# Another order of units in a Winograd convolution on eight cores: both pairs of half 0 ahead of those of half 1

## The chip, the cores and the metric

The kernel runs on the eight NeuronCores of one Trainium2 chip, one image of the batch to each core. The cores do the same work and exchange nothing. The time is device microseconds (us) of the slowest core. Engines are named as in the profile: PE is TensorE, DVE is VectorE, ACT is ScalarE, POOL is GpSimd, SP is SyncE.

## The reference, cut to what matters

```python
# x: (8, 256, 80, 80) f32; W0: (256, 256, 3, 3); lora_A: (8, 256 * 9); lora_B: (256, 8)
def conv(x, w):                     # 3 x 3, stride 1, padding 1
    return conv_general_dilated(x, w, (1, 1), ((1, 1), (1, 1)))

def gn(v, G=32, eps=1e-5):          # group norm: 32 groups of 8 channels, over all pixels
    g = v.reshape(B, G, C // G, H, W)
    m, s = mean(g, (2, 3, 4)), var(g, (2, 3, 4))
    return ((g - m) / sqrt(s + eps)).reshape(v.shape)

z = gn(x)
out = x + conv(z, W0) + 2.0 * einsum("or,brhw->bohw", lora_B, conv(z, lora_A.reshape(8, 256, 3, 3)))
```

The low-rank branch is linear, so it is merged into the filter: W0 + 2 lora_B lora_A.

## The kernel before, in words

**Tiling.** 256 channels are two blocks `c` of 128 partitions; the output has two blocks `co`. The image of 80 rows lies in SBUF in two halves of 40 rows, `xs[:, half, c]`, with a halo row on either side. Along the rows the convolution is done by Winograd's scheme with tiles of four output rows and six points, so that 10 tiles x 80 columns are 800 columns of one half, in two groups `g` of 400. Along the columns the three taps `kw` stay, as shifted reads. The points are 0 and infinity (`ENDS`), plus and minus 0.75 (`PAIR_A`), plus and minus 1.5 (`PAIR_B`).

**Units.** A unit is a half with a pair of points, six in all, in the order of the list `UNITS` (L67). For each unit and block `c`, DVE makes the transformed rows `t_rows` (`start_transform` L871 writes `common`, `end_transform` L889 to L899 writes `t_rows`); ACT rounds them to f16 (`round_hi`, L533) and DVE computes what the rounding lost (`round_lo`, L910). For units 4 and 5 the first step is ACT's (`scale_near`, L518) and an accumulating DMA from POOL's queue (`add_far`, L441). Filters go the same way, point by point: ACT's `round_w` (L500) and DVE's `lo_w` (L847); the filters of `PAIR_B` are made by DVE in three `filter_step`s (L712).

**Products.** A unit has four products (two points x two blocks `co`), each of them 36 matmuls of 128 x 128 by 400 columns: six passes of weights and rows (hi x hi, hi x lo for both blocks, then lo x hi for both), three taps, two groups. ACT copies each product from PSUM to a slot of `prod` (`evacuate`, L577 and L579), which frees its banks for the same product of the next unit. The last unit's products are added to the output by DVE from PSUM (L1063, L1073).

**Outputs.** The output is formed in place in `xs`, so additions to a half begin when all transforms of that half have been made. `add_pair` (L925 to L940) mixes the two points of a pair into sums and differences and adds them to the four output rows of each tile; `add_plane` (L972) adds the planes of the end points to rows 0 and 3. `add_half_pair` (L958 to L967) does the same as `add_pair` for one block `co`. The semaphore `y_done` counts the additions, and the constants `Y_A0` and so on say how many are done at which point. SP stores a half and block when its additions are complete (L365); the last block goes in three pieces (L381).

**The front.** Ahead of the units the filter is merged: PE multiplies lora_A and lora_B into eight PSUM banks (`DELTA_ORDER`, `DELTA_BANK`, L1102) and DVE adds bank after bank to the filter in `MERGE_ORDER` (`merge`, L695). The banks are those into which the first unit's products go, so PE waits for `merged` before them. `take_w_scale` (L825 to L841) is a chain of small DVE steps from the sums of squares to the weight scale, which ACT's first weight rounding (L605, L608) waits for.

**First two units.** These are made block by block and group by group as their data arrives. `FRONT` lists them as (unit, block): (1, 0), (0, 0), (0, 1), (1, 1), and PE multiplies them in that order. After (1, 0) the partial products of unit 1 leave PSUM so that unit 0 can use the banks: ACT's `save_part` (L551), four of them, called in `amid_stats` between the two statistics passes (L458, L463) of the second block's last quarter. PE waits for each before the product of (0, 0) that goes into its banks. What (1, 1) gives later goes to `spare` (`copy_rest`, L567) and is added to the saved part by a DMA of POOL (`add_rest`, L435).

**What sets the order.** Each engine works through its own list in the order in which the code calls it; semaphores hold it at the waits. The lists around the change are `amid_stats` and the unit part of `act`, and in `dve` the lines from the first `merge` to the loop over `s`, which takes units in turn.

Of the kernel before, what the change touches and what calls it, by code (L numbers as in the profile page):

```python
# [39 lines left out]
MERGE_ORDER = ((0, 0), (0, 1), (0, 3), (0, 4), (1, 3), (1, 4), (0, 2), (1, 0), (1, 1), (1, 2))  # L40
# [26 lines left out]
UNITS = [(1, ENDS), (0, ENDS), (0, PAIR_A), (1, PAIR_A), (0, PAIR_B), (1, PAIR_B)]  # L67
UNIT_SLOTS = ((2, 3), (4, 5), (0, 1), (0, 1), (4, 5))
# [50 lines left out]
Y_A0 = Y_PAIR  # L119
Y_ENDS_0 = Y_A0 + 2  # L120
Y_A1 = Y_ENDS_0 + Y_PAIR
Y_ENDS_1 = Y_A1 + 2
Y_B0 = Y_ENDS_1 + NC * TILE_ROWS


def build(nc, x, w0t, lora_t, out):
# [3 lines left out]
    with ExitStack() as ctx:  # L130
# [205 lines left out]
        def _(sp):  # L336
# [32 lines left out]

            for c in range(NC):  # L370
                sp.wait_ge(y_done, Y_ENDS_1 + TILE_ROWS * (c + 1))
                store(0, c)

            sp.wait_ge(y_done, Y_B0 + 2 * TILE_ROWS)
# [4 lines left out]
            for g, (t0, t1, _) in enumerate(LAST_GROUPS):  # L379
                sp.wait_ge(y_done, Y_B0 + TILE_ROWS * (PRODS + 1 + g))  # L380
                sp.dma_start(last_out[:, t0:t1, :], last_rows[:, t0:t1, :]).then_inc(stored, 16)  # L381
# [69 lines left out]
        def _(act):  # L451
# [38 lines left out]
            def round_w(n):  # L490
                if n < FOLDED:

                    act.wait_ge(merged, (2, 4, 9, 6)[n])
# [126 lines left out]
            def amid_stats():  # L620
                save_part(0)
                save_part(1)
                round_hi(0, 0, 1)
                save_part(2)
                save_part(3)
# [19 lines left out]
            for n in range(FOLDED, FOLDED + 2 * NC):  # L645
                round_w(n)
            copy_rest(0)
            round_hi(2, 0)
# [6 lines left out]
            evacuate(2, *PRODUCTS[0])  # L655
# [4 lines left out]
            for k, co in PRODUCTS[1:]:  # L660
                evacuate(2, k, co)
# [5 lines left out]
            act.wait_ge(y_done, Y_A0)  # L667
# [5 lines left out]
            act.wait_ge(y_done, Y_ENDS_0)  # L673
# [4 lines left out]
        def _(dve):  # L678
# [238 lines left out]
            def add_pair(s, y_before):  # L917
# [13 lines left out]
                if y_before is None:  # L931

                    dve.wait_ge(t_ready, done(4 + half, NC - 1))
                else:
                    dve.wait_ge(y_done, y_before)
# [48 lines left out]
            end_transform(1, 0, 0, 1)  # L984
            start_transform(1, 0, 1)
            take_w_scale()
            for n in range(3, 6):
                merge(n)
# [11 lines left out]
            take_pieces(1, range(4, 6))  # L1000
            round_lo(0, 0, 1)
            take_pieces(1, range(6, len(DVE_PIECES[1])))
            for n in range(2, FOLDED):
                lo_w(n)
            take_moments(1)
# [15 lines left out]
            for s in range(LAST):  # L1021
                if s + 2 < len(UNITS):
                    for c in range(NC):
                        round_lo(s + 2, c)
                if s + 3 < LAST:
                    for c in range(NC):
                        transform(s + 3, c)
                if s == 0:
                    for step in range(3):
                        filter_step(step)  # L1030
                if s == 1:
                    lo_w_pair(2)
                if s == 2:
                    add_pair(s, None)
                    dve.wait_ge(y_done, Y_A0)
                    for n in range(PRODS):
                        dve.wait_ge(rest_added[n], 16)
                    add_plane(0, 0, prod[:, :, UNIT_SLOTS[1][0], :])
                    add_plane(0, 3, prod[:, :, UNIT_SLOTS[1][1], :])
                    for c in range(NC):  # L1040
                        transform(LAST, c)
                if s == 3:
                    add_pair(s, None)
                    dve.wait_ge(y_done, Y_A1)
                    add_plane(1, 0, prod[:, :, UNIT_SLOTS[0][0], :])
                    add_plane(1, 3, prod[:, :, UNIT_SLOTS[0][1], :])
                if s == 4:
# [183 lines left out]
```

## Time and profile before

| | |
|---|---|
| time, median of 3 runs | 187.45 us (187.26 to 188.12) |
| profiled execution, its own time | 186.36 us |
| its span, core 0 (the slowest; the others 183.5 to 184.0) | 184.1 us |
| PE busy | 171.6 us, 93% of the span |
| DVE busy | 155.0 us, 84% |
| ACT busy | 95.5 us, 52% |
| POOL busy | 18.3 us, 10% |

All times are us from the first instruction of the profiled execution on core 0. A line of a timeline is the start, the time to the end of the last instruction in it, engine, line of code, operation, tiles and count; a bracket is idle time of the engine ahead of it with what ended it. Instructions of one engine overlap a little, so the time from start to start is shorter than the duration.

### The profile page before, as it was taken

The page shows a single profiled execution, that of the slowest core. Times are in us where ns is not written, and L with a number is a line of the kernel's source. Part 1 is how long each engine was busy: PE and PEld are TensorE (multiplying, and loading weights), DVE is VectorE, ACT ScalarE, POOL GpSimd, SP SyncE. Part 2 cuts the span into 40 slices and gives each one's busy share as a digit, 9 for nine tenths or more (in the row PEclk, how much of TensorE's full clock was granted, in tenths as well). Part 3 has the DMA queues.
Part 4 walks back from the last instruction along what each step waited for, and adds up shares of the span by engine and source line. Part 5 has one row for each costly group of instructions (what it writes and reads, how often), then busy time and mean ns, then how long its engine had stood idle before and what let it go on. Part 6 is the DMA issues. An engine that isn't in the chain of part 4 may idle for free.

```text
span 184.1 us, 2372 instructions; the slowest of 8 cores (183.5 to 184.1 us)
## 1 busy us (share of the span) xinstructions
PE 171.6 (93%) x932; PEld 96.9 (53%) x932; DVE 155.0 (84%) x200; ACT 95.5 (52%) x103; POOL 18.3 (10%) x54
## 2 busy tenths in 40 slices
PE   7199898997999999999999999999999999999980
PEld 4034443553555555555555555555555555555570
DVE  3045799999989999789992479999999999999992
ACT  3396899979869739945696086003670122000000
POOL 5000002000200500131070005100000000000000
PEclk9955555999999999999999999999999999999998
DMA  5999998000090394277129900992000000565637
GB/s 118 269 298 314 336 327 306 8 2 0 0 168 6 67 197 78 44 148 135 33 38 164 151 7 6 165 155 35 0 0 0 4 0 0 222 264 229 261 139 312
DMA packets 9514, 23.04 MB, mean 125 GB/s; under 512 B 520, under 2 KB 5648, under 8 KB 9104
## 3 DMA queue, kind: packets, MB, share of 16 engines
q0 software_dynamic: 6576, 7.28, 26.2%
q1 hardware_dynamic: 2928, 15.62, 24.5%
q8 instruction: 7, 0.11, 0.2%
q14 instruction: 3, 0.02, 0.0%
HBM read 9.07 MB, written 6.55 MB: 85 GB/s over the span
## 4 chain that ended last, share of the span: by engine, by line
DVE 50%; PE 16%; DMA 10%; issue 10%; ACT 10%; POOL 1%; DVEq 0%; SPq 0%; ACTq 0%; POOLq 0%
PE ps L1102 9%; PE ps L1120 7%; DMA common<-xs 7%; DVE xs L940 6%; DVE u L910 5%; DVE common L871 4%; DVE xs L1073 4%; ACT u L533 4%; DVE xs L967 4%; DVE xs L972 4%; DVE xs L1063 4%; DMA prod<-lora_dram 4%; DVE t_rows L899 3%; DVE t_rows L896 2%; DVE w_lo L847 2%
## 5 line engine op out<-in xcount | busy, mean ns | idle before, releaser
L1120 PE MATMUL ps<-u,w_hi 128*128 128x395 f16 (+3 forms) x588 | 104.4, 333 | 1.7 <-ACT prod L551 1.0
L1120 PEld LDWEIGHTS ps<-u,w_hi 128*128 128x128 f16 x588 | 57.6, 99 | 44.2 <-ACT prod L551 2.1
L1120 PE MATMUL ps<-u,w_lo 128*128 128x395 f16 (+3 forms) x294 | 53.6, 329 | 0.0
L1120 PEld LDWEIGHTS ps<-u,w_lo 128*128 128x128 f16 x294 | 28.6, 98 | 20.2
L910 DVE SCALAR_TENSOR_TENSOR u<-t_rows,row_scale,u 128x1600 f16<-128x1600 f32 (+1 forms) x15 | 23.0, 1547 | 2.7 <-ACT u L533 1.7
L579 ACT ACTIVATE prod<-ps,bias,evac_scale 128x800 f32<-128x800 f32 x12 | 11.6, 1014 | 22.7 <-DVE xs L940 13.5
L533 ACT ACTIVATE u<-t_rows,row_scale 128x1600 f16<-128x1600 f32 (+1 forms) x13 | 18.5, 1423 | 7.0 <-DVE t_rows L899 5.2
L1102 PE MATMUL ps<-prod 16*128 16x512 f32 (+1 forms) x20 | 16.1, 988 | 3.9 <-DMA prod<-lora_dram 3.9
L721 DVE BATCH_NORM_STATS2 stats<-xs 128x6 f32<-128x400 f32 x16 | 8.2, 564 | 9.7 <-DMA xs<-x_dram 9.7
L871 DVE SCALAR_TENSOR_TENSOR common<-xs 128x1600 f32<-128x1600 f32 (+2 forms) x13 | 15.3, 1179 | 0.2 <-ACT xs L488 0.2
L896 DVE SCALAR_TENSOR_TENSOR t_rows<-common 128x800 f32<-128x800 f32 x8 | 7.9, 989 | 7.7 <-DMA common<-xs 7.6
L1102 PEld LDWEIGHTS ps<-prod 16*128 16x128 f32 (+1 forms) x20 | 6.0, 316 | 12.2 <-issue 5.7
L488 ACT ACTIVATE xs<-xs,neg_mean 128x1600 f32<-128x1600 f32 (+4 forms) x7 | 10.7, 1541 | 3.0 <-DVE neg_mean L760 2.3
L577 ACT ACTIVATE prod<-ps,evac_scale 128x800 f32<-128x800 f32 x4 | 3.7, 928 | 15.7 <-PE ps L1120 15.7
L940 DVE SCALAR_TENSOR_TENSOR xs<-prod,xs 128x800 f32<-128x800 f32 x12 | 11.2, 985 | 0.0
L972 DVE TENSOR_TENSOR xs<-prod,xs 128x1600 f32<-128x1600 f32 x6 | 10.8, 1821 | 0.1
L1073 DVE SCALAR_TENSOR_TENSOR xs<-ps,evac_scale,xs 128x400 f32<-128x400 f32 (+2 forms) x20 | 9.3, 540 | 0.1
L441 POOL DMA_DIRECT2D common<-xs x4 | 6.8, 1832 | 23.4 <-ACT common L518 23.4
L889 DVE SCALAR_TENSOR_TENSOR t_rows<-xs,common 128x400 f32<-128x400 f32 (+2 forms) x9 | 8.1, 897 | 0.3
L1063 DVE SCALAR_TENSOR_TENSOR xs<-ps,evac_scale,xs 128x800 f32<-128x800 f32 x8 | 7.8, 1043 | 0.1
L899 DVE SCALAR_TENSOR_TENSOR t_rows<-common 128x800 f32<-128x800 f32 x8 | 7.9, 985 | 0.0
L847 DVE SCALAR_TENSOR_TENSOR w_lo<-w_full,w_scale,w_hi 128x768 f16<-128x768 f32 x8 | 7.7, 1012 | 0.0
(102 smaller groups left out, 124.1 us busy)
## 6 DMA issues: line engine op xcount, KB each, us to landing
xs<-x_dram SPq DMA_DIRECT2D x6, 800.0 KB, 14.6
out_dram<-xs SPq DMA_DIRECT2D x3, 1600.0 KB, 5.3
common<-xs POOLq DMA_DIRECT2D x4, 800.0 KB, 10.5
xs<-x_dram SPq DMA_DIRECT2D x4, 400.0 KB, 17.1
prod<-spare POOLq DMA_DIRECT2D x4, 400.0 KB, 4.1
w_full<-w0t_dram SPq DMA_DIRECT2D x2, 768.0 KB, 15.3
prod<-spare POOLq DMA_DIRECT2D x2, 768.0 KB, 7.9
out_dram<-xs SPq DMA_DIRECT2D x1, 800.0 KB, 3.6
```

Source lines behind the costliest of these rows:

```text
L533: nc.scalar.activation(flat(u[:, s % 2, c, 0, tiles_of(g)]), flat(t_rows[:, c, tiles_of(g)]), ACT.Identity, scale=row_scale[:, c:c + 1]).t ...
L579: nc.scalar.activation(dst, src, ACT.Identity, scale=evac_scale[:, j:j + 1], bias=bias[:, SHARE_OF[j], co:co + 1]).then_inc(prod_ready, 1)
L871: nc.vector.scalar_tensor_tensor(out=both_points(common[:, c, tiles], k), in0=two_rows(half, c, near, tiles, k), scalar=scalar, in1=two_ro ...
L896: nc.vector.scalar_tensor_tensor(out=t_rows[:, c, :, 0, :], in0=common[:, c, :, 0, :], scalar=p, in1=common[:, c, :, 1, :], op0=ALU.mult, ...
L899: nc.vector.scalar_tensor_tensor(out=t_rows[:, c, :, 1, :], in0=common[:, c, :, 0, :], scalar=-p, in1=common[:, c, :, 1, :], op0=ALU.mult, ...
L910: nc.vector.scalar_tensor_tensor(out=flat(u[:, s % 2, c, 1, tiles_of(g)]), in0=flat(t_rows[:, c, tiles_of(g)]), scalar=row_scale[:, c:c + ...
L940: nc.vector.scalar_tensor_tensor(out=y, in0=plane(part[:, co, :]), scalar=scalar, in1=y, op0=ALU.mult, op1=ALU.add).then_inc(y_done, 1)
L972: nc.vector.tensor_tensor(y, part.rearrange("p c (t w) -> p c t w", w=W), y, ALU.add).then_inc(y_done, 1)
L1063: nc.vector.scalar_tensor_tensor(out=y, in0=src, scalar=evac_scale[:, at + row:at + row + 1], in1=y, op0=ALU.mult, op1=ALU.add).then_inc(y ...
L1073: nc.vector.scalar_tensor_tensor(out=y, in0=src, scalar=evac_scale[:, at + row:at + row + 1], in1=y, op0=ALU.mult, op1=ALU.add).then_inc(y ...
L1102: nc.tensor.matmul(ps[:, DELTA_BANK[n], 0:cols], lora[0:rows, at:at + P], lora_bb[0:rows, 0:cols], start=True, stop=True).then_inc(delta_r ...
L1120: return nc.tensor.matmul(plane(ps[:, bank_of(k, co) + bank, 0:(t1 - t0) * W])[:, :, o0:o1], w[:, ci, UNITS[s][1][k], kw, co * P:(co + 1) ...
```

## The change

The units of half 0 come one behind the other: ends of half 1, ends of half 0, pair A and pair B of half 0, pair A and pair B of half 1. Slots of `prod`, the weight waits of PE (`W_BASE`) and the counts of `y_done` follow. In DVE's list the loop is written out; the end planes are added by the new function `add_ends`: those of half 0 ahead of unit 3's low parts, those of half 1 after the last transform. Half 0 is complete after its second pair, and both its stores go there. In ACT's list the four saves stand together, and one evacuation of unit 2 goes behind a weight rounding. In the front, the merges of (1, 3) and (1, 4) go ahead of `take_w_scale`, that of (0, 4) behind it, and then the start of a transform; one `round_lo` goes behind two weight parts.

```diff
-MERGE_ORDER = ((0, 0), (0, 1), (0, 3), (0, 4), (1, 3), (1, 4), (0, 2), (1, 0), (1, 1), (1, 2))
+MERGE_ORDER = ((0, 0), (0, 1), (0, 3), (1, 3), (1, 4), (0, 4), (0, 2), (1, 0), (1, 1), (1, 2))
...
-UNITS = [(1, ENDS), (0, ENDS), (0, PAIR_A), (1, PAIR_A), (0, PAIR_B), (1, PAIR_B)]
-UNIT_SLOTS = ((2, 3), (4, 5), (0, 1), (0, 1), (4, 5))
+UNITS = [(1, ENDS), (0, ENDS), (0, PAIR_A), (0, PAIR_B), (1, PAIR_A), (1, PAIR_B)]
+UNIT_SLOTS = ((2, 3), (4, 5), (0, 1), (4, 5), (0, 1))
+W_BASE = {2: 2 * NC, 3: 4 * NC}
...
+            sp.wait_ge(y_done, Y_B0)
             for c in range(NC):
-                sp.wait_ge(y_done, Y_ENDS_1 + TILE_ROWS * (c + 1))
                 store(0, c)
...
-                    act.wait_ge(merged, (2, 4, 9, 6)[n])
+                    act.wait_ge(merged, (2, 6, 9, 5)[n])
...
             def amid_stats():
-                save_part(0)
-                save_part(1)
+                for n in range(PRODS):
+                    save_part(n)
                 round_hi(0, 0, 1)
-                save_part(2)
-                save_part(3)
...
+            round_hi(2, 0)
             copy_rest(0)
-            round_hi(2, 0)
             copy_rest(1)
...
-            evacuate(2, *PRODUCTS[0])
             for c in range(NC):
                 scale_near(4, c)
             for n in range(FOLDED + 2 * NC, len(W_ORDER)):
                 round_w(n)
-            for k, co in PRODUCTS[1:]:
+            for k, co in PRODUCTS:
                 evacuate(2, k, co)
...
-            act.wait_ge(y_done, Y_A0)
+            act.wait_ge(y_done, Y_ENDS_0)
             for k, co in PRODUCTS:
                 evacuate(3, k, co)
...
             end_transform(1, 0, 0, 1)
+            merge(3)
+            merge(4)
+            take_w_scale()
+            merge(5)
             start_transform(1, 0, 1)
-            take_w_scale()
-            for n in range(3, 6):
-                merge(n)
             end_transform(1, 0, 1)
...
             round_lo(0, 0, 0)
-            take_pieces(1, range(4, 6))
-            round_lo(0, 0, 1)
-            take_pieces(1, range(6, len(DVE_PIECES[1])))
+            take_pieces(1, range(4, len(DVE_PIECES[1])))
             for n in range(2, FOLDED):
                 lo_w(n)
+            round_lo(0, 0, 1)
...
+            def add_ends(s):
+                half = UNITS[s][0]
+                dve.wait_ge(prod_ready, PRODS * (s + 1))
+                dve.wait_ge(t_ready, done(5 if half else 3, NC - 1))
                 if s == 1:
...
                     for n in range(PRODS):
                         dve.wait_ge(rest_added[n], 16)
...
+                add_plane(half, 0, prod[:, :, UNIT_SLOTS[s][0], :])
+                add_plane(half, 3, prod[:, :, UNIT_SLOTS[s][1], :])
+
+            round_unit(2)
+            for c in range(NC):
+                transform(3, c)
+            for step in range(3):
+                filter_step(step)
+            add_ends(1)
+            round_unit(3)
+            lo_w_pair(2)
+            for c in range(NC):
+                transform(4, c)
+            round_unit(4)
+            add_pair(2, Y_ENDS_0)
+            for c in range(NC):
+                transform(5, c)
+            add_ends(0)
+            round_unit(5)
+            add_pair(3, Y_A0)
+            dve.wait_ge(y_done, Y_B0)
+            for co in range(NC):
+                add_half_pair(4, co)
...
-                                pe.wait_ge(merged, ((5, 6, 3, 4), (7, 8, 9, 10))[g][n])
+                                pe.wait_ge(merged, ((4, 5, 3, 6), (7, 8, 9, 10))[g][n])
...
-                            if s % 2 == 0 and co + hl == 0:
+                            if s in W_BASE and co + hl == 0:
```

## Rows read from the trace of the kernel before

**Rows 1.** Table of stretches, core 0: busy us (count) by engine, PEclk, DMA share, GB/s.

```profile
26.00:29.23 3.23, 2.65 (x11) 1.47 (x11) 2.71 (x11) 3.01 (x4) 0.00 (x0) 0.50 0.98 334
...
43.12:48.63 5.51, 4.41 (x26) 2.12 (x25) 5.33 (x10) 5.51 (x7) 0.00 (x0) 1.00 0.00 0
48.63:81.16 32.53, 32.53 (x193) 18.79 (x192) 29.21 (x41) 25.98 (x27) 5.51 (x5) 1.00 0.52 95
81.16:105.56 24.40, 24.40 (x145) 14.10 (x144) 18.27 (x14) 13.26 (x12) 5.12 (x4) 1.00 0.73 104
...
154.36:178.90 24.54, 24.54 (x163) 15.31 (x161) 24.26 (x34) 0.93 (x1) 0.00 (x0) 1.00 0.48 201
```

**Rows 2.** Waits of PE: waited for, us in total, times, longest us.

```profile
PE ps L1120 <- ACT prod L551: 1.0, 1, 1.0
```

**Rows 3.** Timeline of ACT from 41 to 48 us.

```profile
41.79 1.75 ACT L551 ACTIVATE prod<-ps,evac_scale 128x800 f32<-128x800 f32 x2 [0.77 <-PE ps L1120]
43.42 0.96 ACT L533 ACTIVATE u<-t_rows,row_scale 128x800 f16<-128x800 f32 x1
44.28 1.74 ACT L551 ACTIVATE prod<-ps,evac_scale 128x800 f32<-128x800 f32 x2
45.90 1.64 ACT L463 ACTIVATE prod<-xs,stats 128x1600 bf16<-128x1600 f32 x1
```

**Rows 4.** Timeline of PE from 41 to 51 us.

```profile
43.12 1.18 PE L1120 MATMUL ps<-u,w_hi 128*128 128x400 f16 x6
45.26 3.53 PE L1120 MATMUL ps<-u,w_hi 128*128 128x400 f16 x18 [0.96 <-ACT prod L551]
48.63 2.20 PE L1120 MATMUL ps<-u,w_lo 128*128 128x400 f16 x12
```

**Rows 5.** Timelines of ACT and PE from 53 to 64 us.

```profile
53.38 0.63 ACT L540 ACTIVATE u<-t_rows,row_scale 128x400 f16<-128x400 f32 x1 [0.42 <-DVE row_scale L811]
...
58.17 0.96 ACT L533 ACTIVATE u<-t_rows,row_scale 128x800 f16<-128x800 f32 x1
...
56.76 4.23 PE L1120 MATMUL ps<-u,w_hi 128*128 128x400 f16 x24
```

**Rows 6.** Timelines of DVE, ACT and PE from 25 to 36 us; last line core 4.

```profile
28.15 1.35 DVE L695 SCALAR_TENSOR_TENSOR w_full<-ps,w_full 128x256 f32<-128x256 f32 x3
...
28.26 0.51 ACT L605 ACTIVATE w_hi<-w_full,w_scale 128x256 f16<-128x256 f32 x1 [0.22 <-DVE w_scale L841]
28.67 0.71 ACT L608 ACTIVATE w_hi<-w_full,w_scale 128x512 f16<-128x512 f32 x1
...
29.23 5.92 PE L1120 MATMUL ps<-u,w_hi 128*128 128x400 f16 x24 [0.57 <-DVE w_full L695]
...
29.46 4.71 PE L1120 MATMUL ps<-u,w_hi 128*128 128x400 f16 x24 [0.57 <-DVE w_full L695]
```

**Rows 7.** DVE: timeline from 93 to 128 us, and groups by line and shape.

```profile
94.01 3.67 DVE L910 SCALAR_TENSOR_TENSOR u<-t_rows,row_scale,u 128x1600 f16<-128x1600 f32 x2
...
108.98 3.80 DVE L847 SCALAR_TENSOR_TENSOR w_lo<-w_full,w_scale,w_hi 128x768 f16<-128x768 f32 x4
...
L972 DVE TENSOR_TENSOR xs<-prod,xs 128x1600 f32<-128x1600 f32 x6 | 10.8, 1821 | 0.1
```

**Rows 8.** Timelines of DVE and PE from 150 us to the end.

```profile
152.43 0.99 DVE L958 TENSOR_TENSOR prod<-prod 128x800 f32<-128x800 f32 x1
...
163.74 7.76 DVE L1063 SCALAR_TENSOR_TENSOR xs<-ps,evac_scale,xs 128x800 f32<-128x800 f32 x8
...
174.69 1.18 PE L1120 MATMUL ps<-u,w_lo 128*128 128x400 f16 x6
...
175.94 2.26 DVE L1073 SCALAR_TENSOR_TENSOR xs<-ps,evac_scale,xs 128x400 f32<-128x400 f32 x4
```

**Rows 9.** POOL: timeline from 75 to 115 us, and landing of its line L435.

```profile
84.88 0.86 POOL L435 DMA_DIRECT2D prod<-spare  x1 [2.81 <-ACT spare L567]
...
DMA to landing us min/median/max: 3.9/4.1/5.2
```

More of the change, by code:

```diff
@@ L118 @@
 Y_PAIR = 3 * NC + 1
[L119 to L123, printed above, removed]
+Y_ENDS_0 = 2
+Y_A0 = Y_ENDS_0 + Y_PAIR
+Y_ENDS_1 = Y_A0 + 2
+Y_B0 = Y_ENDS_1 + Y_PAIR
+Y_LAST = Y_B0 + NC * TILE_ROWS
 def build(nc, x, w0t, lora_t, out):
@@ L367, in store @@
                              ).then_inc(stored, 16)
+            sp.wait_ge(y_done, Y_B0)
             for c in range(NC):
-                sp.wait_ge(y_done, Y_ENDS_1 + TILE_ROWS * (c + 1))
                 store(0, c)
-            sp.wait_ge(y_done, Y_B0 + 2 * TILE_ROWS)
+            sp.wait_ge(y_done, Y_LAST + 2 * TILE_ROWS)
             store(1, 0)
@@ L379, in _ @@
             for g, (t0, t1, _) in enumerate(LAST_GROUPS):
-                sp.wait_ge(y_done, Y_B0 + TILE_ROWS * (PRODS + 1 + g))
+                sp.wait_ge(y_done, Y_LAST + TILE_ROWS * (PRODS + 1 + g))
                 sp.dma_start(last_out[:, t0:t1, :], last_rows[:, t0:t1, :]).then_inc(stored, 16)
@@ L671, in _ @@
                 round_hi(5, c)
-            act.wait_ge(y_done, Y_ENDS_0)
+            act.wait_ge(y_done, Y_A0)
             for k, co in products_of(4):
@@ L930, in add_pair @@
                                                op1=ALU.subtract).then_inc(mix_ready, 1)
[L931 to L935, printed above, removed]
+                dve.wait_ge(y_done, y_before)
                 def add_row(row, part, scalar):
@@ L1020, in _, with round_unit @@
             lo_w_pair(1)
[L1021 to L1030, printed above, removed]
+            def round_unit(s):
+                for c in range(NC):
+                    round_lo(s, c)
@@ L1031, in _ @@
+            def add_ends(s):
+                half = UNITS[s][0]
+                dve.wait_ge(prod_ready, PRODS * (s + 1))
+                dve.wait_ge(t_ready, done(5 if half else 3, NC - 1))
                 if s == 1:
[L1032 to L1035, printed above, removed]
                     for n in range(PRODS):
                         dve.wait_ge(rest_added[n], 16)
[L1038 to L1047, printed above, removed]
-                    dve.wait_ge(y_done, Y_ENDS_1)
-                    for co in range(NC):
-                        add_half_pair(s, co)
+                add_plane(half, 0, prod[:, :, UNIT_SLOTS[s][0], :])
+                add_plane(half, 3, prod[:, :, UNIT_SLOTS[s][1], :])
@@ new lines, in _ @@
+            round_unit(2)
[10 more added lines that the diff above has]
+            add_pair(2, Y_ENDS_0)
+            for c in range(NC):
+                transform(5, c)
+            add_ends(0)
+            round_unit(5)
+            add_pair(3, Y_A0)
@@ L1059, in _ @@
                         if row == 0 or n:
-                            dve.wait_ge(y_done, Y_B0 + (row + 1 if n else 0))
+                            dve.wait_ge(y_done, Y_LAST + (row + 1 if n else 0))
                         y = out_rows(1, co, row).rearrange("p (g t) w -> p g t w", g=NG)
@@ L1069, in _ @@
                         if n == 3:
-                            dve.wait_ge(y_done, Y_B0 + TILE_ROWS * 4)
+                            dve.wait_ge(y_done, Y_LAST + TILE_ROWS * 4)
                         for row in range(TILE_ROWS):
@@ L1188, in _ @@
                     if last_product:
-                        pe.wait_ge(y_done, Y_B0 + TILE_ROWS)
+                        pe.wait_ge(y_done, Y_LAST + TILE_ROWS)
                     split = final and co == 1
@@ L1196, in _ @@
                                 pe.wait_ge(lo_ready if hl else hi_ready, done(s, ci))
-                            if s % 2 == 0 and co + hl == 0:
-                                if w is w_hi:
-                                    pe.wait_ge(whi_ready, NC * s + NC * k + ci + 1)
-                                else:
-                                    pe.wait_ge(wlo_ready, NC * s + NC * k + ci + 1)
+                            if s in W_BASE and co + hl == 0:
+                                pe.wait_ge(whi_ready if w is w_hi else wlo_ready, W_BASE[s] + NC * k + ci + 1)
                             for kw in TAP_ORDER:
```

## The prediction, made before the changed kernel ran

> **What bounds the kernel now.** I read the views in this order: the table of stretches (who is busy when, at which granted clock), TensorE's waits and its timeline around each gap, then the timelines of ScalarE and VectorE around the moved steps, and last the end of the run. In the table [rows 1] the reader is to see that TensorE is busy for the whole of 48.63 to 81.16 us (32.53 of 32.53), of unit 2 (24.40 of 24.40 from 81.16) and of the last unit (24.54 of 24.54), all at granted clock 1.00, which is the 2.4 GHz level. Nothing that other engines do in those 130 us can shorten the run, because the products leave no gap. What is left is ahead of 48.63, where the stretch 43.12 to 48.63 has only 4.41 us of products in 5.51, and the tail behind the last product. So a change of the unit order by itself is worth nothing unless it changes the tail, and the edits to the front are worth what they take out of TensorE's gaps.
>
> **The part saves, where a gain is.** When the first half of unit 1 has been multiplied, ScalarE copies four partial results out of PSUM (L551), and the next unit's first four products reuse those banks, each behind one copy. The list of TensorE's waits puts 1.0 us to this copy, in one wait [rows 2]; the true loss is more. ScalarE now does two copies, then a rounding (L533, 43.42, 0.96 us), then two copies from 44.28 [rows 3]. TensorE starts the stage at 43.12, gets through two products, resumes at 45.26 and reaches the w_lo pass at 48.63 [rows 4]. The 24 products between need 24 x 0.169 = 4.07 us (0.169 is the spacing of the 12 products from 48.63 to the next pass at 50.66, 2.03/12), so the stage stalls 48.63 - 43.12 - 4.07 = 1.44 us. The change does all four copies first. From 41.79 to 43.42 two copies start, 0.815 us apart; then the third starts at 43.42 and the fourth at 44.24 in place of 45.09 (44.28 + 0.815). A copy lasts 0.93 (1.74 - 0.815), so it ends at 45.17 in place of 46.02, and the product behind it, with the same 0.06 us of signalling, moves as far: 0.86 us. I take 0.9 (the rounding slot that leaves is 0.86 from start to start, 0.96 as a busy time; these are the bounds). About 0.5 us of stall is left, since the copies are slower than the products.
>
> What is put late by it: the rounding of tile group 1 starts at about 45.05 and ends at 46.0, against 44.4. TensorE wants that tile only for its second group, at 50.66 less the gain [rows 4], which leaves 3.7 us. The second statistics pass of ScalarE still starts at 45.90 [rows 3], as the five instructions ahead of it are the same ones. VectorE's low part of that group goes behind the remaining statistics and two weight parts, ends near 48.1, and is wanted 12 products into the group, near 51.8. VectorE's moments then begin at the same time as before, so everything that depends on the second half's mean is as early as before, while TensorE comes about 1 us sooner. That is the next wait to check: TensorE reaches (0, 1) at 56.76, and its first tile half is there when ScalarE's 53.38 step ends at 54.01, its second group at 58.17 + 0.96 = 59.13 against a need at 56.76 + 36 x 0.169 = 62.9 [rows 5]. The margins are 2.7 and 3.7 us, so 1 us fits.
>
> **The merges, a small gain.** TensorE's first unit product starts at 29.23, after 0.57 us of waiting for VectorE's merge of bank 2 [rows 6]. The change moves the two merges that free banks 2 and 4 ahead of the weight-scale chain, and the transform's start behind it. The 0.98 us that the transform's start frees there holds the two merges; behind the chain one merge and the transform's start take what three merges took (28.15 to 29.42, 1.27 us; one is about 0.34, the start 0.93). So the weight scale stays where it is, give or take 0.05. The first product then waits only for the middle tap's weights, which ScalarE ends at 28.26 + 0.51 = 28.77 [rows 6]. Its second tap needs the two others, ready at 28.67 + 0.71 = 29.38; today that second tap runs at 29.23 + 0.33 = 29.57 (a product takes 0.33 us here: the granted clock is 0.50, the 1.2 GHz level [rows 1]). So the move is worth 29.57 - 29.42 = 0.15 us and not the 0.57 that the wait shows. At the low end it is 0 (on a core where ScalarE's copies, not TensorE, start the next stage); at the high end, if the clock rises sooner, see the third rival. I take 0.1.
>
> **Unit order, additions and stores, at nothing.** Number of products, tiles and additions is unchanged. Today unit 3 is the second half's pair A and needs no new weights; in the new order it is the first half's pair B and needs them a unit (24.4 us) sooner, and VectorE also does the end additions of half 0 ahead of that unit's low parts. Unit 3 starts at 105.56 [rows 1], so at 104.6 after the change. VectorE's queue: it is through the third filter step at 94.01, as before; then two plane additions, 2 x 1.82 = 3.64, to 97.7; two low parts, 3.67, to 101.3; four low weight parts, 3.80, to 105.1 [rows 7]. TensorE wants the first low part 6 products into the unit, 105.6, where it is there at 99.5; the first low weight part 24 products in, at 108.7, where it is there at 102.3. Margin about 6 us: the cover holds. ScalarE rounds those weights right behind its scale step as it does today, with the evacuation behind instead of ahead. Later units have more room, since their tiles are made a unit ahead. The additions to half 0 end near 146 (an estimate: the same instructions summed in the new order), and its two stores go then, amid unit 4.
>
> **The tail.** Today VectorE is late for the last unit: its half-pair additions run from 152.43 and the first final addition starts at 163.74, though its product was done at 154.36 + 36 x 0.169 = 160.5. By the last product it has nearly caught up: its first group's matmuls end at 175.87 (174.69 + 1.18) and VectorE's additions to it start at 175.94 [rows 8]. With the new order VectorE is free sooner by some 3.7 us (half a pair is 5.65 us, the two between 152.43 and 163.74), but the group it waits for comes from TensorE. So the tail after 175.87 stays about 8.2 us of a 184.1 us span, and the earlier stores are worth 0 to 0.07 us. I take 0.
>
> **The sum.** 0.9 + 0.1 + 0 + 0 = 1.0 us off a profiled execution of 186.36 us (span 184.1 and 2.26 around it): 185.4. The median of the runs shown is 187.45, 1.1 above the profiled one; taken off that, 186.45, and I say 186.4.
>
> **Rivals.** First, the gap moves: TensorE is early for the next unit and waits there for VectorE's moment chain, or the run-to-run spread (187.26 to 188.12) covers it. For it: the moment chain, worked out above, doesn't move. Against it: the 2.7 us margin. Time 187.4.
>
> Second, slower: VectorE's end additions of half 0 sit in its queue ahead of unit 3's low parts, and they wait for four accumulating DMAs of POOL (L435). Every us that the last of these lands after 94.0 is taken from the 6 us margin, so TensorE is stopped if it lands after about 100.1. Its issue stands at 84.88 and landings take 3.9 to 5.2 us [rows 9], so 90.1. For it to decide, POOL would have to be held up by VectorE: if the issue at 81.21 and the one at 84.88 had to wait for VectorE's first pause, which in the new order is the wait itself at 94.0, then two rounds of issue, landing and copy (0.86 + 5.2 + 1.0 each, less the last copy) give 94.0 + 13.1 = 107.1, 7 us late: 186.4 + 7 = 193.4. Against it: the row of 84.88 took 0.86 us amid VectorE's unbroken work. A sentence of the Trainium skill speaks for this rival: SBUF — State Buffer, section "SBUF: two separate sides", holds that while VectorE runs an operation in a two-port mode GpSimd can't write the descriptors of its DMAs, and that the DMA then waits for VectorE's end. [...]
>
> Third, faster still: the clock rises sooner. On core 0 the first 24 products took 5.92 us, part at the lower level; on core 4 they took 4.71 [rows 6]. If the earlier start brought every core to core 4's case, 1.2 us more would go: 185.2. Against it: the slowest of eight cores sets the time, and nothing in the move fixes when the level changes.
>
> That the change doesn't do what it says: the merges give 0.15 and not 0.57, which is in the sum.
>
> **How the numbers follow.** Forecast 186.4, chance 0.62, its own range 185.9 to 187.0; the gap moves, 187.4, 0.25; POOL's DMAs late, 193.4, 0.05; the clock sooner, 185.2, 0.08. The range reaches over the first rival with its spread and toward the third: 185.6 to 187.7. About 0.5%, 0.94 us, is what a measurement of this kernel can tell from no change; the limit is 186.5, just above the forecast, so of the 0.62 some 0.44 falls on the faster side: faster 0.44 + 0.08 = 0.52, same 0.18 + 0.25 = 0.43, slower 0.05.
>
> **What would show it.** Right: in the profile after, the w_lo pass of the first (0, 0) group starts 0.8 to 1.1 us sooner than 48.63 and TensorE has no wait from there to its last product; the first product starts near 28.8 with a wait of some 0.3 us behind it; the span falls as much as the w_lo pass moves. Wrong: a wait of TensorE at (0, 1) or at the start of unit 3, VectorE idle behind the filter steps for POOL's DMAs past 100 us, or a tail longer than 8.2 us after the last product's first group.

## The result and the profile after

Four runs of the changed kernel took 185.71 us (median; 185.54 to 186.12) against 187.35 us (187.14 to 188.12) of the kernel before: a ratio of 0.991, with a 95% interval of 0.9882 to 0.9939, so 1.1 to 2.2 us less. A second series beside other kernels (7 runs, e8 below) gave 0.9937, 0.9914 to 0.9960, so 0.8 to 1.6 us. The two overlap between 0.9914 and 0.9939. The forecast was 186.4, 1.0 us less. Five runs in a slower state of the chip (215 to 216 us), four of the kernel before and one of e12, are left out of all times and ratios here and below.

The table of stretches of the changed kernel, on its slowest core (core 5), for the stretches of [rows 1]; columns as there.

```profile
26.50:29.09 2.59, 2.34 (x12) 1.49 (x11) 2.39 (x11) 2.36 (x4) 0.00 (x0) 0.50 1.00 326
43.00:47.67 4.67, 4.42 (x26) 2.13 (x24) 4.67 (x8) 4.67 (x7) 0.00 (x0) 1.00 0.00 0
47.67:80.20 32.53, 32.53 (x193) 18.80 (x192) 30.00 (x43) 25.82 (x26) 5.54 (x5) 1.00 0.48 87
80.20:104.60 24.40, 24.40 (x145) 14.10 (x144) 24.26 (x19) 14.17 (x13) 5.13 (x4) 1.00 0.80 117
...
153.40:177.90 24.50, 24.50 (x163) 15.30 (x161) 20.81 (x29) 1.02 (x1) 0.00 (x0) 1.00 0.24 94
```

The stage of the part saves is down from 5.51 to 4.67 us with the same 4.4 us of products in it; the 130 us behind it have the same length and no gap, as before.

ScalarE and TensorE in that stage (timelines of core 5; compare [rows 3, 4]):

```profile
41.68 3.38 ACT L552 ACTIVATE prod<-ps,evac_scale 128x800 f32<-128x800 f32 x4 [0.39 <-PE ps L1121]
44.94 0.98 ACT L534 ACTIVATE u<-t_rows,row_scale 128x800 f16<-128x800 f32 x1
45.79 1.64 ACT L464 ACTIVATE prod<-xs,stats 128x1600 bf16<-128x1600 f32 x1
...
43.00 4.83 PE L1121 MATMUL ps<-u,w_hi 128*128 128x400 f16 x24
47.67 2.20 PE L1121 MATMUL ps<-u,w_lo 128*128 128x400 f16 x12
```

The four copies stand in a row, the rounding behind them, and the second statistics pass starts at 45.79 (45.90 before). 24 products take 4.67 us from start to start against 4.07 without a wait, so 0.60 us of stall is left of 1.44.

The front and the next unit (ScalarE and TensorE, timelines of core 5; compare [rows 5, 6]):

```profile
28.44 0.51 ACT L606 ACTIVATE w_hi<-w_full,w_scale 128x256 f16<-128x256 f32 x1 [0.23 <-DVE w_scale L839]
28.85 0.71 ACT L609 ACTIVATE w_hi<-w_full,w_scale 128x512 f16<-128x512 f32 x1
29.09 5.94 PE L1121 MATMUL ps<-u,w_hi 128*128 128x400 f16 x24 [0.25 <-ACT w_hi L606]
...
53.39 0.63 ACT L541 ACTIVATE u<-t_rows,row_scale 128x400 f16<-128x400 f32 x1 [0.41 <-DVE row_scale L809]
...
55.80 4.23 PE L1121 MATMUL ps<-u,w_hi 128*128 128x400 f16 x24
```

TensorE now waits 0.25 us for weights where it waited 0.57 for a merge; the last line has no bracket, so (0, 1) starts without a wait, 1.8 us behind the end of ScalarE's step at 54.02.

VectorE, TensorE and POOL around unit 3 (timelines of core 5, and POOL's lines L436 and L442 with their landings; compare [rows 7, 9]):

```profile
93.05 3.55 DVE L966 TENSOR_TENSOR xs<-prod,xs 128x1600 f32<-128x1600 f32 x2
96.52 3.67 DVE L908 SCALAR_TENSOR_TENSOR u<-t_rows,row_scale,u 128x1600 f16<-128x1600 f32 x2
100.11 3.80 DVE L845 SCALAR_TENSOR_TENSOR w_lo<-w_full,w_scale,w_hi 128x768 f16<-128x768 f32 x4
...
104.60 2.70 PE L1121 MATMUL ps<-u,w_hi 128*128 128x400 f16 x15
...
85.21 0.86 POOL L436 DMA_DIRECT2D prod<-spare  x1 [1.13 <-ACT spare L568]
DMA to landing us min/median/max: 3.9/4.8/6.5
...
L442 POOL DMA_DIRECT2D common<-xs x4: 1679/1832/1987, 91.3 to 112.4; - x4
```

The end additions start at 93.05 without a wait, since the last of POOL's four additions had landed by 85.21 + 6.5 = 91.7 at the latest; low parts and weights of unit 3 are ready before TensorE comes at 104.60.

The end (timelines of SP, VectorE and TensorE, core 5; compare [rows 8]):

```profile
146.21 23.88 SPq L366 DMA_DIRECT2D out_dram<-xs  x3
...
160.42 3.93 DVE L1064 SCALAR_TENSOR_TENSOR xs<-ps,evac_scale,xs 128x800 f32<-128x800 f32 x4
165.80 3.93 DVE L1064 SCALAR_TENSOR_TENSOR xs<-ps,evac_scale,xs 128x800 f32<-128x800 f32 x4 [1.46 <-PE ps L1121]
...
174.95 4.93 DVE L1074 SCALAR_TENSOR_TENSOR xs<-ps,evac_scale,xs 128x400 f32<-128x400 f32 x12 [0.79 <-PE ps L1121]
...
173.74 1.18 PE L1121 MATMUL ps<-u,w_lo 128*128 128x400 f16 x6
```

Half 0 is stored from 146.21. VectorE starts the final additions at 160.42 in place of 163.74 and then waits for TensorE twice. From the end of the last product's first group (174.92) to VectorE's last addition it takes as long as before, 4.96 us against 4.99; to the end of the span it takes 8.55 us against 8.23, because the stretch behind the last addition was 3.59 us on this core against 3.24.

**Why one pair of profiles doesn't give the size.** The spans of the slowest cores, 184.1 and 183.5 us, differ by only 0.6. Each core's run can be cut at three rows of its timeline: the start of the norm product (L1107, L1108 after), the start of the w_lo pass of (0, 0), and the end of VectorE's last addition. On these two cores the pieces are 26.34 + 22.29 + 132.23 and 26.52 + 21.15 + 132.21: 1.14 us less in the middle, where the change is, 0.2 more ahead of it, where nothing was changed, and 0.35 more from the last addition to the end (over all eight cores that piece is 3.22 to 3.69 us before and 3.13 to 3.59 after, so the change did not lengthen it). The start of the norm product lay between 25.2 and 28.0 us over all cores of all kernels run here, as the first loads landed. So below the middle piece is compared, over eight cores, and the times for the sum.

### The profile page after: what moved, and what is told of

The parts are those of the page before. It is cut to its first block, busy times and chain, and to the rows that moved or that the text cites. A ratio compares the mean times of both kernels' runs of the same rounds, so it can differ in the third digit from the quotient of the medians.

```text
span 183.5 us, 2374 instructions; the slowest of 8 cores (182.0 to 183.5 us)
## 1 busy us (share of the span) xinstructions
PE 171.8 (94%) x932; PEld 96.9 (53%) x932; DVE 155.1 (85%) x200; ACT 95.5 (52%) x103; POOL 18.4 (10%) x54
## 3 DMA queue, kind: packets, MB, share of 16 engines
q0 software_dynamic: 6576, 7.28, 26.2%
q1 hardware_dynamic: 2928, 15.62, 25.2%
## 4 chain that ended last, share of the span: by engine, by line
PE 87%; DMA 4%; DVE 3%; ACT 2%; issue 1%; SPq 0%; POOL 0%; DVEq 0%; POOLq 0%
PE ps L1121 78%; PE ps L1103 9%; DMA prod<-lora_dram 4%; DVE xs L1074 2%; ACT prod L552 2%; PE ps L1089 1%; PE ps L1108 0%; POOL prod L388 0%; ACT w_hi L606 0%; SPq L355 0%; DVEq L131 0%; SPq L356 0%; DVE lora_bound L827 0%; DVE w_inverse L837 0%; DVE w_bound L831 0%
## 5 line engine op out<-in xcount | busy, mean ns | idle before, releaser
L442 POOL DMA_DIRECT2D common<-xs x4 | 6.8, 1832 | 21.5 <-ACT common L519 21.5
```

## The experiments

Each of the twelve was timed in 6 to 12 runs beside 11 to 26 of the kernel before on the same chip. The three series (e1 to e4, e5 to e8, e9 to e12) ran on three chips, so times compare within a series, and ratios across. In this table "to w_lo" runs from the norm product to the w_lo pass of (1, 0), "stage" from the w_lo pass of (1, 0)'s second group to that of (0, 0) (so it is one w_lo pass, 2.03 us, longer than the 5.51 and 4.67 above), "middle" from the norm product to the latter, "rest" from there to the end of VectorE's last addition; least and most of the eight cores of one profile each.

| kernel | to w_lo | stage | middle | rest | time, us | ratio to before (95%) |
|---|---|---|---|---|---|---|
| before | 7.43-8.68 | 7.54-7.87 | 21.40-22.32 | 132.21-132.23 | 187.13 to 187.39 | 1 |
| changed, again (e8) | 7.33-8.53 | 6.70-7.22 | 20.64-21.33 | 132.21-132.22 | 186.11 | 0.9937 (0.9914-0.9960) |
| saves alone (e1) | 7.48-8.28 | 6.70-6.98 | 20.54-21.08 | 132.21-132.46 | 186.33 | 0.9947 (0.9928-0.9966) |
| merges alone (e2) | 7.41-8.52 | 7.54-8.02 | 21.49-22.16 | 132.21-132.22 | 186.86 | 0.9993 (0.9975-1.0012) |
| order alone (e3) | 7.86-9.02 | 7.54-7.55 | 21.50-22.67 | 132.21-132.22 | 186.96 | 0.9989 (0.9975-1.0003) |
| saves and merges (e4) | 7.48-8.62 | 6.69-7.06 | 20.64-21.42 | 132.21-132.40 | 185.84 | 0.9927 (0.9908-0.9947) |
| product order (e5) | 7.37-8.97 | 6.10-7.21 | 20.67-21.17 | 132.21-132.22 | 186.15 | 0.9935 (0.9912-0.9958) |
| e5, old unit order (e6) | 7.48-8.93 | 6.09-7.12 | 20.67-21.13 | 132.21-132.42 | 185.80 | 0.9927 (0.9901-0.9953) |
| low part's old place (e7) | 7.32-8.89 | 6.69-7.24 | 20.64-21.69 | 132.21-132.22 | 185.95 | 0.9933 (0.9909-0.9957) |
| e5 and early low part (e9) | 7.36-8.91 | 6.10-6.26 | 19.72-21.11 | 132.21-132.37 | 185.61 | 0.9910 (0.9883-0.9937) |
| e9, old unit order (e10) | 7.33-8.57 | 6.10-6.29 | 19.72-20.77 | 132.22-133.47 | 185.78 | 0.9930 (0.9904-0.9956) |
| early low part alone (e11) | 7.27-8.78 | 6.69-7.28 | 20.64-21.58 | 132.21-132.22 | 186.26 | 0.9939 (0.9916-0.9961) |
| e9, old merges (e12) | 7.55-9.00 | 6.09-6.10 | 19.75-21.20 | 132.21-132.25 | 185.74 | 0.9908 (0.9885-0.9932) |

**e1, the saves alone.** The kernel before with:

```diff
             def amid_stats():
-                save_part(0)
-                save_part(1)
+                for n in range(PRODS):
+                    save_part(n)
                 round_hi(0, 0, 1)
-                save_part(2)
-                save_part(3)
...
-            take_pieces(1, range(4, 6))
-            round_lo(0, 0, 1)
-            take_pieces(1, range(6, len(DVE_PIECES[1])))
+            take_pieces(1, range(4, len(DVE_PIECES[1])))
             for n in range(2, FOLDED):
                 lo_w(n)
+            round_lo(0, 0, 1)
```

> The kernel before with the four saves together and one low part moved behind two weight parts, nothing else. If the gain comes from the front (my theory) this alone gives most of it: 0.85 us below the kernel before, and in the trace the w_hi stage of the first (0, 0) group, 5.51 us from start to start before, takes 4.67. If the unit order with its earlier additions and stores is what paid (the rival), this gives the same 0.85 us in that stage but less than 0.9 of the 1.6 us measured, and the order alone gives the rest.

Measured: 0.9947, 1.0 us of 187.13 (0.6 to 1.3), and the stage falls from 7.54 to 6.70 where the copies are on time. My theory holds. Where ScalarE comes late to the copies, the gain is the same: the least middle falls from 21.40 to 20.54. But "rest" grew on four cores, to 132.46 on core 1: there VectorE, in the old unit order, got through the half-pair and final additions only at 175.11, so that its first additions to the last product began at 175.21, while TensorE had that group done at 173.74 + 1.18 = 174.92. The chain of waits of that core, and its TensorE:

```profile
170.77 4.34 DVE xs L1070 x8
...
175.21 0.15 DVE xs L1070
...
173.74 1.18 PE L1117 MATMUL ps<-u,w_lo 128*128 128x400 f16 x6
```

**e2, the merges alone.** Shown in part; `MERGE_ORDER` and two counts of `merged` follow, as in the change.

```diff
-            start_transform(1, 0, 1)
-            take_w_scale()
-            for n in range(3, 6):
-                merge(n)
+            merge(3)
+            merge(4)
+            take_w_scale()
+            merge(5)
+            start_transform(1, 0, 1)
             end_transform(1, 0, 1)
```

> The kernel before with the merges and the start of one transform moved around the weight scale, nothing else. My theory: the first unit product starts 2.57 us behind the norm product in place of 2.88, its second tap waits for weights, and 0.1 to 0.3 us of time goes. The rival that the clock rises sooner because of it: 1.0 us or more goes, and the 24 products that follow take under 5 us on every core.

Measured: 0.9993, 0.13 us, with an interval that holds zero (0.2 us slower to 0.5 faster). The first product does start 2.57 us behind the norm product on every core, 0.31 sooner; little of that reaches the w_lo pass (7.41 to 8.52 against 7.43 to 8.68). At the fourth product 0.13 us is left: it starts 3.73 us behind the norm product against 3.86, on every core. But the same edit makes VectorE's next transform late: the write of its rows starts 3.16 us behind the norm product against 3.08, ScalarE's rounding waits for it, and ScalarE comes to the copies as much later. On the cores where it goes to them without idle time, the first copy starts 14.67 to 14.72 us behind the norm product against 14.59 to 14.60, and the least middle rises from 21.40 to 21.49. The rounding's wait, in e1 (core 2, the old merges) and in e4 (core 4, the new):

```profile
30.47 0.96 ACT L533 ACTIVATE u<-t_rows,row_scale 128x800 f16<-128x800 f32 x1 [0.23 <-DVE t_rows L887]
...
30.77 0.96 ACT L533 ACTIVATE u<-t_rows,row_scale 128x800 f16<-128x800 f32 x1 [0.33 <-DVE t_rows L887]
```

So the merges give TensorE 0.13 us at its fourth product (whether that is kept to the w_lo pass, the spread over the cores hides), and cost 0.09 on the cores where ScalarE sets the stage. The rival that the clock rises sooner everywhere is refuted: core 7 still needs 5.94 us for 24 products (this is TensorE's timeline there).

```profile
29.31 5.94 PE L1121 MATMUL ps<-u,w_hi 128*128 128x400 f16 x24 [0.25 <-ACT w_hi L605]
```

**e3, the order alone.** The changed kernel with the edits of e1 and e2 taken back (shown in part; the low part and the counts go back too):

```diff
+                save_part(0)
+                save_part(1)
-                for n in range(PRODS):
-                    save_part(n)
                 round_hi(0, 0, 1)
+                save_part(2)
+                save_part(3)
...
+            start_transform(1, 0, 1)
+            take_w_scale()
+            for n in range(3, 6):
+                merge(n)
-            merge(3)
-            merge(4)
-            take_w_scale()
-            merge(5)
-            start_transform(1, 0, 1)
```

> The changed unit order, additions, slots and stores with the front of the kernel before (saves, merges and the low part where they were). My theory: no change, within 0.2 us, since TensorE has no gap from 48.6 us to its end in either order. The rival (order, earlier stores or a free VectorE at the end pay): 0.5 us or more below the kernel before.

Measured: 0.9989, 0.2 us, and again the interval holds zero (0.06 slower to 0.5 faster). VectorE has room in this kernel; its waits from 150 us on its slowest core show 5 us, and the time doesn't fall, as its rest stays at 132.2:

```profile
DVE prod L954 <- ACT prod L580: 2.8, 1, 2.8
DVE xs L1066 <- PE ps L1123: 1.5, 1, 1.5
DVE xs L1076 <- PE ps L1123: 0.8, 1, 0.8
```

**e4, both front edits, old order.** The diffs of e1 and e2 together on the kernel before.

> The kernel before with both edits of the front (saves and merges) and the old unit order. My theory: as the changed kernel, 1.0 to 1.6 us below the kernel before. The rival that the order pays: 0.5 us or more slower than the changed kernel.

Measured: 0.9927, 1.4 us, within the intervals of the changed kernel. The whole gain that can be measured is in the front.

**e5, TensorE keeps behind the copies.** The body of the loop, left out below, stays as it was:

```diff
                 for g in range(NG):
-                    for w, hl in ((w_hi, 0), (w_hi, 1), (w_lo, 0)):
-                        for n, (k, co) in enumerate(PRODUCTS):
+                    passes = [(w, hl, n) for w, hl in ((w_hi, 0), (w_hi, 1), (w_lo, 0)) for n in range(PRODS)]
+                    if (s, ci, g) == (0, 0, 0):
+                        passes = [(w_hi, hl, n) for n in range(PRODS) for hl in range(2)] + passes[2 * PRODS:]
+                    for w, hl, n in passes:
+                        k, co = PRODUCTS[n]
...
```

> The changed kernel, with TensorE's first group of (0, 0) taken product by product (hi x hi, then hi x lo of one product, 6 matmuls of 1.02 us, against a copy every 0.815 us) so that it no longer outruns the copies. My theory (the stage is bound by the copies, and what is gained there is kept to the end): the stage from the w_lo pass of (1, 0) to that of (0, 0), 6.70 us in the changed kernel, takes 6.1 to 6.2, and the time falls by a further 0.4 to 0.6 us. The rival of the prediction (the gap moves to (0, 1), whose rows hang on VectorE's moments): the stage shortens as much, a wait of TensorE appears ahead of (0, 1), and the time stays.

Measured: 0.9935, as the changed kernel. Half of it came as expected: where TensorE comes late (to w_lo 8.6 us or more) the stage takes 6.10 and no wait stands at (0, 1). But the middle doesn't fall under 20.67 on any core, and the least before this edit was 20.64. The reason on core 2 is another wait: with 6 matmuls per product the hi x lo pass comes after 3 of them, and VectorE's low part, behind four statistics pieces, isn't there (timelines of TensorE and VectorE):

```profile
43.26 3.73 PE L1121 MATMUL ps<-u,w_hi 128*128 128x400 f16 x21 [0.78 <-DVE u L908]
...
42.17 1.04 DVE L908 SCALAR_TENSOR_TENSOR u<-t_rows,row_scale,u 128x800 f16<-128x800 f32 x1
```

So the gap moved after all, to a place that neither theory had named.

**e6, the same in the old order.** The edit of e5 on the kernel of e4.

> The same product order and both front edits, with the old order of units, additions and stores. If the order is worth nothing, this is as fast as the run with the new order. My theory after the first runs: the order gives VectorE room at the end, which is worth something only when TensorE comes sooner; in the old order VectorE then sets the end, the stretch from the w_lo pass of (0, 0) to VectorE's last addition, 132.2 us before, grows to 132.4 to 132.8 on all cores, and the time is 0.2 to 0.6 us above that of the new order.

Measured: 0.9927, no slower than e5. The rest grew on one core only, to 132.42. My expectation for the order missed here, since the middle had not fallen either.

**e7, the low part of the second group in its old place.** The second part of e1's diff taken back in the changed kernel.

> The changed kernel with one edit undone: the low part of the second tile group of (0, 0) stands where it was, amid VectorE's statistics, though its high part now comes 1.6 us later. VectorE then waits there for ScalarE some 0.7 us and its moments come that much later. My theory (2.7 us of margin at (0, 1)): the time stays within 0.2 us of the changed kernel, no wait of TensorE appears. The rival (moments are what TensorE waits for next): 0.5 us or more slower, with a wait of TensorE ahead of (0, 1).

Measured: 0.9933, as the changed kernel, and TensorE has no wait. The delay was larger than I had said: VectorE sat for 1.95 us and its moments began at 50.40 (timeline of the slowest core), 23.75 us behind the norm product; in the changed kernel it is 21.69 to 21.77.

```profile
46.62 1.05 DVE L908 SCALAR_TENSOR_TENSOR u<-t_rows,row_scale,u 128x800 f16<-128x800 f32 x1 [1.95 <-ACT u L534]
...
50.40 0.39 DVE L778 BATCH_NORM_AGGREGATE turn_in<-stats 128x2 f32<-128x54 f32 x1
```

The margin ahead of (0, 1) took all of it (on core 0, where least is left, ScalarE's step ends at 54.83 and TensorE comes at 55.09); in the time this edit of the change neither costs nor gives anything.

**e8, the changed kernel again.**

> The changed kernel once more, beside the others. My theory: 1.0 to 1.4 us below the kernel before, the sum of what the saves, the merges and the order gave alone (0.99, 0.13 and 0.2 us by their ratios); the rival that the parts help each other: 1.6 us or more.

Measured: 0.9937, 1.2 us: the sum of the parts, not more.

**e9, product order and an early low part.** e5 and

```diff
-            take_pieces(1, range(4))
             round_lo(0, 0, 0)
+            take_pieces(1, range(4))
```

> The product order of the run before it, and VectorE's low part of the first tile group of (0, 0) ahead of its four statistics pieces. Theory: in the product order, cores whose clock rose early waited 0.8 us for that low part, so that the stretch from the norm product to the w_lo pass of (0, 0) never fell under 20.67 us; with the low part 1.9 us sooner that floor goes, the stage takes 6.1 to 6.2 us on every core, the stretch 19.7 to 21.2, and the time falls 0.3 to 0.7 us below the changed kernel. Rival (the cores whose data comes last set the time, and the stage doesn't matter to them): as the changed kernel, within 0.2 us.

Measured: the stage is 6.10 to 6.26 on all cores and the least middle falls to 19.72; the wait of e5 is gone (TensorE, core 0):

```profile
42.25 4.24 PE L1121 MATMUL ps<-u,w_hi 128*128 128x400 f16 x24
```

The time is 185.61, ratio 0.9910. The changed kernel wasn't run on this chip, but e11 was, whose pieces are the changed kernel's: 186.26. The ratios' intervals overlap with those of e11 and of the changed kernel, so that e9 beats it is likely and not shown.

On the three cores with the least middle (0, 3 and 7) the rest is 132.36 in place of 132.21, and here the first rival of the prediction shows: the tiles of (0, 1) are only just there. On core 0 ScalarE's step ends at 54.39 and TensorE starts at 54.46; its weight loads then wait for the next tiles of ScalarE and VectorE, and 24 products take 4.39 us in place of 4.23 (PEld is TensorE's weight load).

```profile
54.46 4.39 PE L1121 MATMUL ps<-u,w_hi 128*128 128x400 f16 x24
...
55.55 0.79 PEld L1121 LDWEIGHTS ps<-u,w_hi 128*128 128x128 f16 x6 [0.31 <-ACT u L541]
...
56.64 1.81 PEld L1121 LDWEIGHTS ps<-u,w_hi 128*128 128x128 f16 x12 [0.30 <-DVE u L908]
```

**e10, the same in the old order.** e9's edits on the kernel of e4.

> The same with the old order of units, additions and stores. If the new order's room for VectorE is worth something once TensorE comes sooner still: the stretch from the w_lo pass of (0, 0) to VectorE's last addition grows from 132.2 to 132.5 or more on most cores, and the time is 0.3 us or more above that of the new order. If the order is worth nothing: the same time and 132.2 throughout.

Measured: the rest grows on seven of eight cores, to as much as 133.47, where the new order has 132.21, or 132.36 through the tiles of (0, 1). VectorE is what is late: on core 2 it waits 7.5 us for the far rows in the middle of the run, as in the kernel before (4.07 + 3.53; on core 0 of e9 it is 1.2), and has no other wait behind 100 us (its waits from 100 us on, and a line of its chain):

```profile
DVE t_rows L894 <- DMA common<-xs: 7.5, 2, 4.0
...
169.90 4.34 DVE xs L1071 x8
...
174.34 0.15 DVE xs L1071
```

On this core TensorE had the last product's first group done at 173.21, and VectorE came to it 1.1 us later. The sum of middle and rest averages 153.1 us here, 152.6 in e9 and 153.1 in the changed kernel (e8): what e9's edits gave, the old order takes back. In the times (185.78 against 185.61) this isn't clear of the intervals.

**e11, the early low part alone.** e9's last diff on the changed kernel.

> The changed kernel with the low part of the first tile group moved ahead of the statistics, without the product order. Theory: nothing, as the copies and not the low part bound its stage: 6.70 us as in the changed kernel (to 7.2 where the clock rose early), time within 0.2 us of it. Rival (the low part is the bound in the changed kernel too): the stage falls under 6.5.

Measured: 0.9939, stage 6.69 to 7.28: nothing, as expected. The copies bound the changed kernel's stage.

**e12, e9 with the merges where they stood.** e2's diff taken back.

> The product order and the early low part with the merges where they stood before the change. Theory: the first product comes 2.88 us behind the norm product in place of 2.57; 0.1 to 0.3 us slower than with the merges moved. Rival (the merges only shift the first tap and the clock takes it back): no difference.

Measured: 0.9908 against e9's 0.9910. The first product is 0.31 us later (2.88 behind the norm product) and the time is the same: my expectation of 0.1 to 0.3 missed, and the rival's outcome came. Its reason, the clock, isn't shown; e2's rows show another, that the merges give TensorE 0.13 us and cost ScalarE 0.09.

## Why the prediction was right, and where it missed

**The bound.** TensorE without a gap from the (0, 0) stage to the end, so that only the front and the tail can give: held. From the w_lo pass of (0, 0) to TensorE's last product it is 130.1 us on every core of the kernel before, of the changed kernel and of e1 to e8, and e3 and e4 show it from both sides. In e9 and e10, where TensorE comes a further 0.9 us sooner, it is 130.3 on some cores, through (0, 1).

**The saves, 0.9.** Held: 0.84 in the trace (5.51 to 4.67), 1.0 by the time. (24 x 0.169 is 4.06 and not 4.07, which changes nothing.) The margins that I gave for what is put late by it held too (e7, no wait at (0, 1)).

**The merges, 0.1.** The first product came 0.31 us sooner, and the second tap is what waits, as worked out; 0.13 us of it is left at the fourth product. The term that I had wrong is VectorE's: I counted 1.27 us behind the weight scale for one merge and the transform's start, and they took 1.35 (28.33 to 29.68 on core 5: the start took 1.01 and not 0.93, with the write that reads its result right behind it). On the cores where ScalarE sets the stage I put the gain at 0, and it is a loss of 0.09. The time gives 0.13 and, with the other edits, 0 (e12); nothing clear of zero.

**Order, additions and stores, 0.** e3 can't be told from zero. The queue at unit 3 went as worked out, each step some 1 us sooner: 93.05, 96.52, 100.11 against my 94.0, 97.7, 101.3. Half 0's stores go at 146.21 against my 146. The step that missed is a reason, not the number: I called the order worth nothing because VectorE had "nearly caught up" in the kernel before. That was so with TensorE's old timing. Once the front gives TensorE 0.9 us, VectorE in the old order is late by 0.1 to 0.25 us on some cores (e1, e4), and by up to 1.1 with more (e10). The order pays nothing by itself; in the pieces it keeps what the front gains, and in the times no run shows this (e4 0.9927 against e8 0.9937; e10 and e9 within their intervals).

**The sum.** 1.0 was at the low end: the two series give 1.6 (1.1 to 2.2) and 1.2 (0.8 to 1.6). The first median, 185.71, lies below the range that I gave the forecast itself (185.9 to 187.0) and within the whole range only because that reached toward the third rival, whose mechanism didn't come; that much is luck. The second, 186.11, lies within both. The terms by their ratios are 1.0 + 0.13 + 0.2 = 1.3 us; which of the small ones is more than zero stays open. The saves gave 0.84 to 0.86, whichever engine the stage waits for. That the least middle went from 21.40 to only 20.64 comes from the merges: without them (e1) it is 20.54. ScalarE is what the stage waits for there (on core 4 of e8 its statistics pass ends at 41.07, and the first copy has started at 40.97 with no idle time ahead).

**The signs.** The w_lo pass came 0.96 us sooner than 48.63 and TensorE had no wait behind it, as said. The first product starts at 29.09 on core 5, where the norm product is 0.18 later than on core 0, so at 28.91 by core 0's time, against my 28.8. Two signs failed: the span fell by 0.6 and not by as much as the w_lo pass moved, and the tail, 8.55 us, was longer than 8.2, which I had named as a sign of being wrong. Both hang on pieces ahead of the change and behind the last addition, which vary as much from core to core in one run. And VectorE was free for the final additions 3.3 us sooner, not 3.7.

**The rivals.** The gap moving to (0, 1): no wait in the changed kernel. My margin of 2.7 us was core 0's, where TensorE comes late; on core 4 of the kernel before it was 1.8 (54.26 to 56.10), on core 0 of the changed kernel it is 1.0 (53.52 to 54.52), and on core 0 of e9 it is 0.07, with 0.15 us lost. POOL's additions late: landed by 91.7, 8 us ahead of the point of decision. The sentence of the Trainium skill that spoke for it (SBUF — State Buffer, section "SBUF: two separate sides") is about VectorE's two-port modes. No run here shows in which mode VectorE's operations ran. What the rows show is that POOL's issues of L442 at 91.3 to 94.8 lie beside VectorE's filter step and its plane addition at 93.05, and that all four issues of that line lasted 1.68 to 1.99 us, as in the kernel before, where they mostly stood beside other work. The clock sooner: the 24 first products take 5.04 to 6.16 us in the changed kernel, against 4.71 to 5.99, so no.

## What to carry to other kernels

When an engine's waits are few, cost each from start to start of the stage around it, not by the wait that the list shows: 1.0 us was listed, 1.44 were there, and reordering four copies gave 0.84 of it with no new work. Before calling a reordering on another engine worthless, ask how much slack that engine has once the bounding engine comes sooner; run it with the gain and without. And cut every core's run at fixed rows: the part that was changed moved by 1 us here while unchanged parts moved by as much from core to core.

## What the runs showed that I had not expected

The stretch from the norm product to the first w_lo pass, which does the same work in each run, takes 7.3 to 9.0 us from core to core. On core 0 of the kernel before the record shows why it is long there: the granted clock is 0.50 up to 32 us, 0.66 from 32 to 33 and 1.00 from 33. On other cores (4 and 7) the record shows 1.00 throughout, though their eight warm products ahead take the same 1.87 us as core 0's at 0.50; so that the clock rose sooner there is read from the lengths alone. And the middle had a floor, 20.64 to 20.67 us, that two different things made: ScalarE's copies in the changed kernel, VectorE's low part in e5. Taking away the first showed only the second; it took both edits to reach 19.72. There the tiles of (0, 1) are the next bound: the 0.15 us in e9's rest.
